# The LoRA's t is computed with its rank rows on the partitions, and the transposes of t are dropped

### What is the reference?

```python
def lora_add(base, inp, A, B):
    Ab = A[layer_idx][lora_indices]
    Bb = B[layer_idx][lora_indices]
    t = jnp.einsum('bri,bni->bnr', Ab, inp)
    return base + jnp.einsum('bor,bnr->bno', Bb, t) * SCALE
gate = lora_add(jnp.einsum('bnh,fh->bnf', x, W_gate), x, A_gate, B_gate)
up = lora_add(jnp.einsum('bnh,fh->bnf', x, W_up), x, A_up, B_up)
act = jax.nn.silu(gate) * up
down = lora_add(jnp.einsum('bnf,hf->bnh', act, W_down), act, A_down, B_down)
...
dense = x @ weight.T + bias
out = jnp.where(query_sel[:, None] & row_sel[None, :], dense, jnp.zeros((), dense.dtype))
```

### Which lines change?

t is computed transposed: A, sorted by a new ScalarE copy (`sort_a`) into 64 gate columns and 64 up columns, is the stationary operand, and x is the moving one, so that rank rows lie on the partitions. VectorE masks t with a new mask `own_cols` and writes its two parts straight into `t_T`; the transposes and ScalarE's copy after them are gone. In `add_lora` the two halves of the partitions are now gate and up of one block. So B is gathered per block, twice per step, half the bytes each, and the gate and up of block 0 are complete before those of block 1; `silu` and `times_up` wait for each block. In the first step the matmuls of t come one group of six matmuls later. Some tiles move into `wd_raw`; the last piece of `wd` is loaded later, and the mask of the second phase is made by GpSimd once `wd` is split.

```diff
+    a_turned = [sb("a_turned", [P, HC * P]), wd_raw[:, (FC - 1) * H:FC * H]]
     act_stage = sb("act_stage", [P, 2, 512])
-    t_masked = sb("t_masked", [P, 2, 2, BPB, RANK])
-    t_split = sb("t_split", [P, 2, 2, 2, RB])
...
-    own_batch = sb("own_batch", [P, 2, BPB, 2 * RANK])
+    own_half = wd_raw[:, 0:2 * P].rearrange("p (g b t) -> p g b t", g=2, b=BPB)
+    own_cols = sb("own_cols", [P, P], BF16)
...
-                if i:
+                if i and g - THIRDS < len(WD_PIECES) - 1:
                     load_wd(g - THIRDS)
...
+        load_wd(len(WD_PIECES) - 1)
...
-            pool.indirect_dma_start(
-                out=b_raw[:, B_HOME[j], 0:2 * WIDTH[j]], out_offset=None, in_=b_gu[j],
-                in_offset=bass.IndirectOffsetOnAxis(ap=pair_rows[:, i:i + 1], axis=0)).then_inc(ld_b[j], 16)
+            for u in range(2):
+                n = 2 * i + u
+                pool.indirect_dma_start(
+                    out=b_raw[:, B_HOME[j], u * w:(u + 1) * w], out_offset=None, in_=b_gu[j].rearrange("r (g n) -> (r g) n", g=2),
+                    in_offset=bass.IndirectOffsetOnAxis(ap=half_rows[:, n:n + 1], axis=0)).then_inc(ld_b[j], 16)
...
+        pool.wait_ge(wd_lo, FC)
+        pool.memset(own_batch[:, :, :], LORA_SCALE).then_inc(consts, 1)
...
+        def sort_a(i, v):
+            act.wait_ge(ld_a[v], 16 * BPB * (i + 1))
+            if not isinstance(i, int) or i:
+                act.wait_ge(t_done, i)
+            act.activation(a_turned[v][:, :].rearrange("p (m b r) -> p m b r", b=BPB, r=RANK),
+                           a_raw[:, v, :, :, :].rearrange("p b c (g r) -> p (c g) b r", g=2), ACT.Copy).then_inc(a_ready, 1)
...
-        def copy_tT(i):
-            act.wait_ge(tT_done, i + 1)
-            act.activation(t_T[:, :, :, :].rearrange("p g s t -> p (g s t)"), bank[6][:, :], ACT.Copy).then_inc(tT_copied, 1)
...
         def silu(i, j, steps):
-            act.wait_ge(gate_done, steps)
             if not isinstance(steps, int) or steps > 1:
                 act.wait_ge(turned_out, 16 * (steps - 1))
             for u in range(2):
+                act.wait_ge(gate_done, 2 * steps - 1 + u)
                 act.activation(stage_squares(j, u), acc_squares(j, 0, u), ACT.Silu).then_inc(silu_done, 1)
...
+            sort_a(0, 0)
             split_b_hi(0, 0, first=True)
-            copy_tT(0)
+            sort_a(0, 1)
             split_w_hi(1)
...
+                    for u in range(2):
+                        sort_a(i, u)
                     split_x_hi(i, 0)
                     split_x_hi(i, 1)
...
         def adapters_in(i):
             dve.wait_ge(t_done, i + 1)
-            t_ps = bank[6][:, 0:2 * P].rearrange("p (u b g r) -> p u b g r", u=2, b=BPB, g=2)
-            for v in range(2):
-                dve.tensor_tensor(t_masked[:, :, v, :, :].rearrange("p g b r -> p b g r"), t_ps[:, v],
-                                  own_batch[:, v, :, :].rearrange("p b (g r) -> p b g r", g=2), ALU.mult).then_inc(t_step, 1)
-            masked = t_masked[:, :, :, :, :].rearrange("p g u b r -> p g u (b r)")
-            dve.wait_ge(t_step, 3 * i + 2)
-            dve.tensor_copy(t_split[:, :, 0, :, :].bitcast(F32R), masked).then_inc(t_step, 1)
-            dve.wait_ge(t_step, 3 * i + 3)
-            dve.tensor_tensor(t_split[:, :, 1, :, :], masked, t_split[:, :, 0, :, :], ALU.subtract).then_inc(t_ready, 1)
+            own = own_cols[:, :].unsqueeze(1).to_broadcast([P, 2, P])
+            dve.tensor_tensor(t_masked[:, :, :], bank[6][:, 0:2 * P].rearrange("p (u t) -> p u t", u=2), own, ALU.mult).then_inc(t_step, 1)
+            dve.wait_ge(t_step, 2 * i + 1)
+            dve.tensor_copy(t_T[:, :, 0, :], t_masked[:, :, :]).then_inc(t_step, 1)
+            dve.wait_ge(t_step, 2 * i + 2)
+            split_lo(dve, t_T[:, :, 1, :], t_masked[:, :, :], t_T[:, :, 0, :]).then_inc(t_ready, 1)
...
-            dve.wait_ge(up_done, steps)
             for u in range(2):
+                dve.wait_ge(up_done, 2 * steps - 1 + u)
...
         def adapters_in(i):
             for v in range(2):
                 pe.wait_ge(ld_x[v], 16 * i + 16)
-                pe.wait_ge(ld_a[v], 16 * BPB * (i + 1))
+                pe.wait_ge(a_ready, 2 * i + v + 1)
                 for c in range(HC):
-                    last = pe.matmul(bank[6][:, v * P:(v + 1) * P], x_raw[:, v, c, :], a_raw[:, v, :, c, :],
+                    last = pe.matmul(bank[6][:, v * P:(v + 1) * P], a_turned[v][:, c * P:(c + 1) * P], x_raw[:, v, c, :],
                                      start=(c == 0), stop=(c == HC - 1))
             last.then_inc(t_done, 1)
-
-        def adapters_T(i):
-            pe.wait_ge(consts, 5)
-            pe.wait_ge(t_ready, i + 1)
-            for gu in range(2):
-                for part in range(2):
-                    last = pe.transpose(bank[6][:, (2 * gu + part) * P:(2 * gu + part + 1) * P],
-                                        t_split[:, gu, part, :, :].rearrange("p u r -> p (u r)"), ident[:, :])
-            last.then_inc(tT_done, 1)
...
-            for gu, done in ((0, gate_done), (1, up_done)):
+            for u in range(2):
                 for ts, bs in ((0, 0), (1, 0), (0, 1)):
-                    for u in range(2):
-                        own = slice(u * RB, (u + 1) * RB)
-                        last = pe.matmul(acc(j, gu, u), t_T[own, gu, ts, :], b_split[own, v, bs, gu * w:(gu + 1) * w],
+                    for gu, done in ((0, gate_done), (1, up_done)):
+                        own = slice(gu * RB, (gu + 1) * RB)
+                        last = pe.matmul(acc(j, gu, u), t_T[own, u, ts, :], b_split[own, v, bs, u * w:(u + 1) * w],
                                          start=False, stop=(bs == 1))
-                last.then_inc(done, 1)
+                        if bs:
+                            last.then_inc(done, 1)
...
-                    if gu and c == HC - 2:
+                    if gu and c == HC - 1:
                         adapters_in(0)
-                    if gu and c == HC - 1:
-                        adapters_T(0)
                     pe.wait_ge(w_lo, w_count(0, c, gu))
                     for u in range(2):
                         chunk(0, gu, u, c)
-            pe.wait_ge(tT_copied, 1)
+            pe.wait_ge(t_ready, 1)
             add_lora(0, 0)
...
-                pe.wait_ge(tT_copied, i)
+                pe.wait_ge(t_ready, i)
                 adapters_in(i)
             if j == 0:
                 pe.wait_ge(x_lo, 2 * i + 2)
             project(j, 0, 1)
-            if j == 0:
-                adapters_T(i)
             for u in range(2):
                 pe.wait_ge(silu_done, 2 * g - 1 + u)
                 last = project(j, 1, u)
                 if j == THIRDS - 1:
                     last.then_inc(x_used, 1)
             if j == 0:
-                pe.wait_ge(tT_copied, i + 1)
+                pe.wait_ge(t_ready, i + 1)
             add_lora(j, g)
```

More of the change, by code:

```diff
@@ L87, in build @@
     at_first = sb("at_first", [P, 2, D_GROUPS[0][1] * P], F32R)
+    a_turned = [sb("a_turned", [P, HC * P]), wd_raw[:, (FC - 1) * H:FC * H]]
     act_stage = sb("act_stage", [P, 2, 512])
-    t_masked = sb("t_masked", [P, 2, 2, BPB, RANK])
-    t_split = sb("t_split", [P, 2, 2, 2, RB])
+    t_masked = sb("t_masked", [P, 2, P])
     t_T = sb("t_T", [P, 2, 2, P], F32R)
@@ L101, in build @@
     b_rows = sb("b_rows", [P, BLOCKS], I32)
-    pair_rows = sb("pair_rows", [P, PAIRS], I32)
-    row_max = sb("row_max", [P, BLOCKS])
-    row_sum = sb("row_sum", [P, BLOCKS])
+    gate_or_up = sb("gate_or_up", [P, 1], I32)
+    half_rows = sb("half_rows", [P, BLOCKS], I32)
     query = sb("query", [P, BLOCKS])
-    cluster_sel = sb("cluster_sel", [CLUSTERS, P], BF16)
     warm = sb("warm", [P, 1])
@@ L126, in build @@
     down_flat = down_sb.rearrange("p c t -> p (c t)")
-    td_masked = t_masked[:, 0, 0, :, :]
-    td_split = t_split[:, 0, 0, :, :]
+    td_masked = t_masked[:, 0, 0:RB].rearrange("p (b r) -> p b r", b=BPB)
+    td_split = t_masked[:, 1, :].rearrange("p (s r) -> p s r", s=2)
     td_T = t_T[:, 0, 0, :]
@@ L142, in build @@
     onehot = scratch(H // 2)[0:CLUSTERS, :].bitcast(BF16)
+    cluster_sel = scratch(P // 2)[0:CLUSTERS, :].bitcast(BF16)
+    own_batch = scratch(RB).rearrange("p (b r) -> p b r", b=BPB)
+    row_max = scratch(BLOCKS)
+    row_sum = scratch(BLOCKS)
     hits = scratch(BLOCKS * CLUSTERS // 2).bitcast(BF16).rearrange("p (n c) -> p n c", n=BLOCKS)
@@ L158, in build @@
     x_hi, x_lo, w_hi, w_lo, b_hi, b_lo = (sem(n) for n in ("x_hi", "x_lo", "w_hi", "w_lo", "b_hi", "b_lo"))
-    t_done, t_step, t_ready, tT_done, tT_copied = (sem(n) for n in ("t_done", "t_step", "t_ready", "tT_done", "tT_copied"))
+    t_done, t_step, t_ready, a_ready = (sem(n) for n in ("t_done", "t_step", "t_ready", "a_ready"))
     gate_done, up_done, silu_done, act_done = (sem(n) for n in ("gate_done", "up_done", "silu_done", "act_done"))
@@ L395, in _ @@
```

(55 more changed lines are left out.)

### Where does the old version spend its time?

One profiled execution on the slowest core, in us unless ns is written; L12 is line 12 of the kernel. 1 busy time (PEld: TensorE's weight loads), 2 busy tenths in 40 slices (PEclk: granted clock), 3 DMA queues, 4 the chain that ended last, 5 costly groups with the idle time before them and its releaser, 6 DMA issues.

```text
span 268.8 us, 4743 instructions
## 1 busy us (share of the span) xinstructions
PE 259.0 (96%) x1655; PEld 232.1 (86%) x1655; DVE 129.5 (48%) x248; ACT 93.6 (35%) x172; POOL 35.0 (13%) x39
## 2 busy tenths in 40 slices
PE   8999999999999999999999999999999999999990
PEld 6787798878898777988788998999999999999970
DVE  2749646323336050461274983536352525263675
ACT  5536523230222030240335672515151524242343
POOL 2105003100021000201000104121212111112000
PEclk9999999999999999999999999999999999999996
DMA  6978737733779647498255556460404040101008
GB/s 203 311 279 273 250 129 223 235 86 110 222 225 282 183 124 218 109 251 251 55 143 208 171 169 174 125 159 27 132 0 132 0 132 10 68 32 50 0 2 312
DMA packets 39632, 40.76 MB, mean 152 GB/s; under 512 B 8098, under 2 KB 29602, under 8 KB 39618
## 3 DMA queue, kind: packets, MB, share of 16 engines
q1 hardware_dynamic: 37216, 32.33, 40.0%
q0 software_dynamic: 2112, 7.73, 9.3%
q10 hardware_dynamic: 290, 0.52, 0.7%
HBM read 32.71 MB, written 7.86 MB: 151 GB/s over the span
## 4 chain that ended last, share of the span: by engine, by line
PE 85%; SPq 5%; DMA 3%; DVE 2%; issue 2%; ACT 1%; ACTq 0%; DVEq 0%
PE bank L876 41%; PE bank L968 22%; PE bank L996 9%; PE bank L893 6%; PE bank L861 3%; PE bank L983 1%; DMA act_T<-wgu 1%; SPq L281 1%; SPq L328 1%; SPq L282 1%; PE bank L990 1%; ACT bank L619 1%; DMA wd_raw<-assign 1%; PE bank L870 1%; DVE act_stage L676 0%
## 5 line engine op out<-in xcount | busy, mean ns | idle before, releaser
L876 PE MATMUL bank<-w_split,x_split 128*128 128x512 f32 (+1 forms) x576 | 124.0, 371 | 0.6 <-DVE w_split L254 0.5
L876 PEld LDWEIGHTS bank<-w_split,x_split 128*128 128x128 f32 x576 | 101.2, 188 | 19.3 <-issue 3.0
L968 PE MATMUL bank<-w_split,b_split 128*128 128x288 f32 (+1 forms) x336 | 49.1, 298 | 0.0
L968 PEld LDWEIGHTS bank<-w_split,b_split 128*128 128x128 f32 (+1 forms) x336 | 45.2, 188 | 0.0
L676 DVE TENSOR_TENSOR act_stage<-act_stage,bank 128x512 f32<-128x512 f32 (+1 forms) x24 | 14.3, 638 | 54.1 <-ACT act_stage L472 39.7
L472 ACT ACTIVATE act_stage<-bank 128x512 f32<-128x512 f32 (+1 forms) x24 | 12.2, 560 | 53.8 <-PE bank L893 48.4
L415 POOL DMA_INDIRECT b_raw<-b_gu,pair_rows x12 | 13.1, 1096 | 105.7 <-DVE b_split L254 87.1
L968 PE MATMUL bank<-w_split,at_first 128*128 128x288 f32 x192 | 26.8, 295 | 0.0
L968 PEld LDWEIGHTS bank<-w_split,at_first 128*128 128x128 f32 x192 | 25.8, 188 | 0.2 <-issue 0.2
L996 PE MATMUL bank<-w_split,b_split 128*128 128x288 f32 x168 | 24.3, 297 | 0.0
L996 PEld LDWEIGHTS bank<-w_split,b_split 128*128 128x128 f32 x168 | 22.8, 188 | 0.2 <-DVE b_split L254 0.2
(11 more groups left out here) (82 smaller groups left out, 199.6 us busy)
## 6 DMA issues: line engine op xcount, KB each, us to landing
turned<-act_stage SPq DMA_DIRECT2D x8, 512.0 KB, 2.9
act_T<-turned SPq DMA_DIRECT2D x64, 64.0 KB
wd_raw<-wdT SPq DMA_DIRECT2D x5, 512.0 KB, 4.4
x_raw<-xT SPq DMA_DIRECT2D x8, 256.0 KB, 2.9
a_raw<-a_gu SPq DMA_DIRECT2D x32, 64.0 KB, 2.3
act_T<-wgu SPq DMA_DIRECT2D x4, 512.0 KB, 5.2
act_T<-x_tok SPq DMA_DIRECT2D x8, 256.0 KB, 2.8
out<-act_T SPq DMA_DIRECT2D x8, 256.0 KB, 2.2
```

Source lines behind the costliest of these rows:

```text
L876: last = pe.matmul(acc(j, gu, u), x_part(u, xs, c), w_part(j, c, ws, gu), start=(c == 0 and (xs, ws) == (0, 0)), stop=False)
L968: last = pe.matmul(bank[2 * q + half][:, 0:HALF], at_part(as_, k, k + 1)[0:r, :], wd_split[0:r, k, ws, wd_cols(q, half)], start=(k == 0 an ...
```

### What were the times without the change?

| | |
|---|---|
| median of three runs | 271.73 us |
| the profiled execution's own time | 270.92 us |
| its span | 268.8 us |
| TensorE busy | 259.0 us, 96% of the span |
| VectorE, ScalarE, GpSimd busy | 129.5, 93.6 and 35.0 us |
| granted TensorE clock, mean of the span | 0.992 |
| TensorE in the chain that ended last | 85% |
| the DMA engines' moved data | 40.76 MB, mean 152 GB/s |

### Faster or slower?

Change in run time: -0.57%.

The changed kernel takes 270.44 us (median of 10 runs, 269.99 to 271.61). The kernel before, on the same chip, takes 272.12 us (271.56 to 272.72, 10 runs). The ratio is 0.9943, with a 95% interval of 0.9926 to 0.9961, so the change gains 1.7 us, or 0.57%.

A forecast was written before the change was run, and what follows sets the result against it. The prediction took TensorE, busy for 96% of the span, as the bound where the change acts. Its terms, -1.3 (transposes) + 0.3 (first pair) + 0.5 (third step) = -0.5 us, gave 271.2 us, range 269.9 to 272.6 us.

The forecast's parts named there:

- within 0.3%: Case that the changed kernel's time stays within 0.3% of the kernel before; chance 0.46, against 0.38 faster and 0.16 slower.
- The forecast's two losses: First LoRA of the first pair 0.3 us later, and third step's weights 0.5 us later through the second gather of B.
- The transposes' term: Later pairs: the four transposes of t leave TensorE's chain, 0.44 us a pair, a gain of 1.3 us in three pairs.
- The first pair's loss: First pair: t comes later, B's low part follows on VectorE, the LoRA begins at about 20.9 not 20.56 us; loss 0.3 us.
- The second gather's term: Third step: a second gather delays the weights' split by up to 1.4 us, 0.9 reaching TensorE; half taken, 0.5 us.
- The slack of 0.5 us: Third step, kernel before: weights split at 34.37 us, taken by TensorE at 34.85, so a delay is partly absorbed.
- The feared ways to the slower side: First LoRA 1.3 us late for the second gather, third step 0.9 late, second phase's B gather adding 1 us: 273.6 us.

### Why was the prediction right in its range and wrong in its size?

The forecast was 271.2 us, a gain of 0.5 us, with 269.9 to 272.6 us as its range and "within 0.3%" as the likeliest case. Measured were 270.44 us and a gain of 1.7 us (0.57%, the ratio's interval 0.9926 to 0.9961). The sign and the range held; the size and the likeliest case did not.

**The main cause.** The gain is TensorE's time for the transposes of t in the three later pairs, which the change drops. With them left out of the kernel before, and the rest of the change left out too, it took 270.26 us against 271.74, a ratio of 0.9942 (0.9921 to 0.9964), as much as the whole change. With four transposes a pair put back into the changed kernel it took 272.47 us, 2.0 us more than without them. TensorE has hardly a gap in these stretches, so what it need not do comes off the end.

**The rest of the change costs something while the transposes are there.** With the transposes put back, the changed kernel is 0.23% slower than before (0.06 to 0.39%), which is 0.2 to 1.1 us. The forecast's two losses, 0.8 us together, lie in that interval. With no transposes of the later pairs on either side the two kernels are alike (0.9943 and 0.9942, each to about 0.2%), and no loss shows. The intervals are too wide to say whether the losses really shrink when the transposes go.

**The transposes' term was right in kind and a little too small.** The forecast took 0.44 us for each of three pairs, 1.3 us. From a later pair's start to its first LoRA the chain went from 13.46 us (43.85 to 57.31) to 12.95 us (81.40 to 94.35): 0.51 us each, 1.5 us in three. The kernel before, without its row of the four transposes (0.44 us, at 51.40):

```profile
43.85 2.99 PE bank L876 x12
46.84 1.78 PE bank L861 x16
48.62 2.78 PE bank L876 x12
...
51.84 5.47 PE bank L876 x24
57.31 1.59 PE bank L893 x12
```

The 0.07 us more are in the matmuls around the transposes, 2.78 and 5.47 us before, 8.18 us in one stretch now. The f32 transposes here had a mean of 274 ns, but the four together took only 0.44 us of the chain, so the sum goes by the chain and not by four means, which would be 1.1 us a pair. The Trainium skill ("TensorE: Matmul & The Clock Gate", Part 4: PE-mode transpose) gives about 275 ns for a 128x128 bf16 transpose in a kernel, and says that a copy out of the PSUM has to follow. The trace agrees with that duration.

**The first pair's loss was right where it was made; how much of it reached the end is open.** The forecast said that t comes later, that B's low part stands behind it on VectorE, and that the first LoRA begins 0.3 us later. Counted from the first long stretch of matmuls, it began 13.63 us after it (8.03 to 21.66) and before 13.30 us after (7.26 to 20.56): 0.33 us later, with TensorE idle for 1.23 us. With the matmuls of t one group earlier that wait was gone, but the kernel took 269.92 us, 0.5 us less, which is within the noise. What the forecast missed is that the kernel before can itself wait in this stretch: in a second trace of it TensorE idled 0.58 us in front of the third step. Counted the same way, the third step's LoRA was over 37.21 us after the start in the changed kernel (8.03 to 45.24), 37.18 us after in that second trace (7.65 to 44.83), and 36.59 us after in the first (7.26 to 43.85). Against the second trace the loss was taken up by a wait that was already there; against the first, 0.62 us were lost.

**The second gather's term was the step that failed.** The forecast let GpSimd's second gather delay B of the second step by up to 1.4 us and took 0.5 us for TensorE. In the changed kernel TensorE did not wait before the third step; its 48 matmuls there took 8.06 us and not 7.85, at most 0.2 us. The second gather itself took GpSimd 1.96 us, more than the 1.4 us supposed, but B was ready for ScalarE 8.4 us after the first gather had begun, and in the kernel before 7.4 and 8.4 us after in two traces. So the one gather of before took as long in one of its runs as the two do. The slack of 0.5 us was read from a single trace of a run that was 1.2 us faster than the median. Nor do the first pair's 0.3 us and this 0.5 us add up: TensorE comes later to the third step by the first loss, and waits that much less for the same weights. In the changed kernel the weights' split ended at 35.77 us and TensorE took them at 36.02. But with t's matmuls one group earlier, and so without the first loss, it did not wait there either (34.72 and 34.94 us). The extra gathers are not free as such: alone in the kernel before they cost 0.29% (0.08 to 0.5%), of which the trace shows 0.2 us before the third step and 0.33 us as a wait of the transposes for t, which stands behind B on VectorE. The changed kernel has no transposes there and needs t only at the LoRA: VectorE had it ready at 53.21 us, and the LoRA began at 58.12 us.

**What closes the sum.** The gain that stands against both traces of before is that of the later pairs. Against the second trace of before (span 270.3 us), the changed kernel (268.6 us) began its long stretch of matmuls 0.38 us later, lost 0.03 us in the first pair, gained 1.59 us from there to the last pair's first LoRA (86.92 to 85.33 us), and 0.01 us up to the second phase's first transpose. After it 0.51 us are gained, of which 0.36 us are a wait of the dense layer for VectorE that the second trace of before has and the first has not. That wait can't be put down to the change. The sum is 1.7 us. Against the first trace (span 268.8 us) it began 0.77 us later, lost 0.62 us up to the end of the third step's LoRA, gained 1.62 us in the three later pairs (86.95 to 85.33 us), and lost 0.03 us behind them: a sum of 0.2 us. So the later pairs give 1.6 us in both, and what is left between the traces is mostly when the first loads landed and two waits that the kernel before has in one trace and not in the other.

**The feared ways to the slower side.** That the first LoRA would wait for the second gather did not come: the sorted copy of the second block's A was done at 16.82 us, and t's matmuls began at 17.27. Nor did the mask and the gather of the second phase, now held back until `wd` is split, add a wait: TensorE idled 0.53 us before the first transpose there, and 0.48 and 0.56 us in the two traces of before.

### What carries over to other kernels?

Where TensorE runs without gaps, choose the stationary operand so that a product comes out in the layout in which it is used next; each transposing matmul saved is then worth what the chain gives it, not its mean duration. Before a slack under a microsecond is used in a sum, look at a second run's trace, or compare the traced run's time with the median. And place a helper's new work by what stands behind it in its engine's order: VectorE's split of B cost 1.2 us of idle TensorE only because a t that came later stood in front of it. Last, don't add up two delays on the way to one point: the later arrival hides part of the other.

### What did the runs show that was not expected?

- A gather's time on GpSimd did not follow its bytes: 12 gathers took 13.1 us, and 24 of half the size 25.4 us. The shortest took 0.94 us, with whole rows and with half rows.
- The load of a small table can set the start of a phase. With silu and the product released only after both blocks' LoRA, the changed kernel took 1.0 us more (271.42 against 270.44 us), because SyncE's queue issued the load of `assign` 0.7 us later and VectorE's work for the second phase stood behind that load. When TensorE came earlier, with t's matmuls one group earlier, it waited 0.90 us there and not 0.53.
- The transposes were worth more in the changed kernel than in the one before: put back they cost 2.0 us (270.44 to 272.47 us), left out of the kernel before they gave 1.5 us (271.74 to 270.26 us). The intervals of about 0.2% each leave room for the two to be equal.
- In two runs of one program, ScalarE could read the second step's B 7.4 and 8.4 us after its gather had begun; this turned a slack of 0.5 us into a wait of 0.58 us.
